# Two transformer-Mamba layers over sixteen pairs of sequences on one core: another order of the attention's maximum passes, joined LayerNorms and earlier row spreads

## The chip, the cores and the metric

The kernel runs on one core of a Trainium2 chip. The metric is the device time in microseconds of one execution, as a median of several. Engines are called PE (TensorE, the matmuls; PEld are its weight loads), VectorE or DVE, ACT (ScalarE), POOL (GpSimd) and SP (SyncE, which issues the DMAs here). Each engine takes its instructions in the order in which they are written; semaphores order the engines among each other.

## The reference

The input is 32 sequences of 256 tokens with 128 channels. Four blocks follow, each as `x = x + block(_layernorm(x))`; all but the last normalise once more inside, or add their own residual:

```python
x = x + _L0_attn_ref(_layernorm(x), ...)   # 16 heads of 8, rope, causal softmax
x = x + _L0_ffn_ref(_layernorm(x), ...)    # x' = x + attention(layernorm(x, ln1_w)) ; x' + moe(layernorm(x', ln2_w)), 8 experts, top 2
x = x + _L1_attn_ref(_layernorm(x), ...)   # Mamba: x' + W_out((scan + u * D) * silu(z)), on _layer_norm(x', ln_g, ln_b)
x = x + _L1_ffn_ref(_layernorm(x), ...)    # 16 experts, top 4

# inside the Mamba block
u, z = split(W_in @ xn); u = silu(conv4(u) + conv_b)
dt_in, Bm, Cm = split(W_x @ u)
dt = softplus(W_dt @ dt_in + dt_bias)
h = exp(dt * A) * h + dt * Bm * u          # 256 channels x 16 states, along the time
y = sum_n(h * Cm) + u * D
```

So in front of the second attention, of the second MoE's LayerNorm and of the Mamba projections a LayerNorm is applied to a LayerNorm's result.

## The kernel before

The sequences go through in 16 pairs of 2 x 256 = 512 tokens. A pair has a front half (both attentions) and a back half (first MoE, Mamba, second MoE). Each engine's program is a function `together(a, b)`, an order written out by hand, in which the steps of the front half of pair `a` stand between those of the back half of pair `b = a - 1`. It runs once with a front half alone, 15 times with both (a round), and once with a back half alone (the last round). `front(step, ...)` and `back(step, ...)` issue a step for the one or the other.

The back half: `up`, `down0` and `add0` are the eight experts of the first MoE; `stats_b`, `apply_b` two LayerNorms (POOL's `power` gives the reciprocal root between them); `nb_turn` transposes, `yn_copy` brings the result from PSUM; `project_in` makes u and z, `u_copy` and `convolve` follow, `silu_u`, `project_x` (B, C and the input of dt), `split_bc` (B and C in three bf16 parts), `project_dt`, softplus on ACT and VectorE, `dt_u`. Then 16 chunks (`chunks`: 8 groups g of two states, 2 halves d of the channels): `dt_b_u`, `scan`, `times_c` on VectorE, `decays` on ACT, `sum_y` on PE, which adds the scan into PSUM and frees the scan's buffer. A group needs four rows of B and C spread over the partitions: `spread_row(g, k)` on PE, `row_copy(g, k)` on ACT; k = 0, 1 are read by `dt_b_u`, k = 2, 3 by `times_c`. They share one PSUM buffer, so each spread waits for the copy before it. `finish_y`, `project_out`, `add_out`, a LayerNorm, `logits1` and the second MoE (`gate_up`, `load_gate_up`, `activate`, `down1`, `weigh1`, `add1`) end the half.

The front half, once for each attention: `x_turn`, `qk`, `v`; q and k are split in bf16 parts (`first_parts`, `rests`, `second_parts`, `third_parts`), written by SP's DMAs to a scratch tensor and read back stacked (`part_scratch`). A maximum step is `max_pass(a, s, g)` on PE, six for each sequence s, and `maximum(a, s, g)` on VectorE, which reduces the scores of that pass; two PSUM buffers take turns. `max_turn`, `first_part`, `second_part` and two small DMAs bring the maxima to the stacked q. `attend` makes the scores again, `exponent` on ACT takes the exponentials, PE multiplies with the values; `normalise` divides on VectorE.

Around the change PE's order is: `up(7)`, `down0(6)`, `max_pass(0, 0, 0)`, `down0(7)`, `max_pass(0, 0, 1)`, four more passes, `nb_turn`, one pass, `project_in` twice, and so on. In the chunk loop (`SCORES_AT`, `OUT_AT`, `NEXT_AT`) stand two attends in each of the first five chunks, the first attention's output in chunks 5 to 8 and the projections of the second attention in chunk 10. Behind the loop come `max_pass(1, 0, 0..3)`, then `project_out`; on VectorE two maxima, then `finish_y`.

Lines of the profile that are spoken of: L1022 `add0`, L863 and L871 the LayerNorm's statistics, L877 its application, L1615 `power`, L1060 `convolve`, L940 `maximum`, L516 and L518 `max_pass`, L1125 `dt_b_u`, L1099 `scan`, L703 `sum_y`, L679 `spread_row`, L1473 `row_copy`, L568 the first of the value products, L918 `rests` of the second attention, L421 and L430 SP's part DMAs, L1404 `xf_copy`, the first step of ACT in the back half.

## Time and profile before

| | us |
|---|---|
| median of 3 runs | 5369.25 (5358.85 to 5374.32) |
| the profiled execution, its own time | 5359.75 |
| its span, first to last instruction | 5357.9 |
| PE busy | 3859.4 (72%) |
| PE's weight loads busy | 2533.9 (47%) |
| VectorE busy | 3446.6 (64%) |
| ACT busy | 2102.8 (39%) |
| POOL busy | 625.7 (12%) |

Busy times are unions of the instructions' spans. Weight loads run beside matmuls. A share is a mean over the whole span, which holds stretches with different limits; idle time of an engine costs only where something waits for that engine. The granted clock is a share of PE's full speed: 1.00 is 2.4 GHz, 0.50 is 1.2 GHz, and what lies between is a mean over the stretch. Windows are given in us from the start of the span.

### The profile page before, as it was taken

What the parts mean: (1) busy time and instruction counts of PE and PEld (TensorE: products, weight loads), DVE (VectorE), ACT (ScalarE), POOL (GpSimd) and SP (SyncE); (2) the same over time, 40 slices, a digit from 0 to 9 for tenths busy, and PEclk for the clock granted to TensorE, in tenths of its full rate; (3) what the DMA queues carried; (4) which work ended last, traced back from release to release, by engine and by line L of the source; (5) the groups of instructions that cost most, each with busy time, mean ns of one, the idle gap of its engine ahead of it and who ended that gap; (6) DMA issues with size and microseconds to landing.
All of it is one profiled execution on the core that took longest, in us unless ns stands there. A gap on an engine that the chain in (4) does not pass through costs nothing.

```text
span 5357.9 us, 67772 instructions
## 1 busy us (share of the span) xinstructions
PE 3859.4 (72%) x23040; PEld 2533.9 (47%) x23040; DVE 3446.6 (64%) x6145; ACT 2102.8 (39%) x3731; POOL 625.7 (12%) x484
## 2 busy tenths in 40 slices
PE   3577768686677777768676777767777777686766
PEld 2444536354363544536445364543635445364533
DVE  2357576665757657576575756657576575766757
ACT  1243344433345343344433444333353433444343
POOL 0001102011020100102011020100201011020111
PEclk7688888887888878888887887877888888888878
DMA  3111111011111111110111110111110111101100
GB/s 84 28 29 28 29 29 25 9 28 32 27 30 17 16 30 28 30 29 12 22 28 32 27 30 3 28 32 27 30 22 12 30 28 30 29 16 16 28 3 3
DMA packets 82081, 135.90 MB, mean 25 GB/s; under 512 B 14202, under 2 KB 75794, under 8 KB 76946
## 3 DMA queue, kind: packets, MB, share of 16 engines
q1 hardware_dynamic: 81684, 130.87, 15.4%
q8 instruction: 217, 3.56, 0.3%
q14 instruction: 180, 1.47, 0.1%
HBM read 87.83 MB, written 42.99 MB: 24 GB/s over the span
## 4 chain that ended last, share of the span: by engine, by line
PE 36%; issue 36%; DVE 15%; ACT 7%; POOL 3%; DMA 2%; SPq 1%; DVEq 0%; ACTq 0%; POOLq 0%
PE ps_bb L749 5%; DVE sb_hst L1099 4%; PE ps_am L568 4%; PE ps_sc L518 3%; PE ps_bc L725 2%; PE ps_sc L516 2%; PE ps_bc L726 2%; PE ps_bc L727 2%; PE ps_sc L543 2%; ACT sb_tmp L1382 2%; PE ps_am L570 1%; POOL sb_parts L1620 1%; PE ps_sc L541 1%; PE ps_bc L695 1%; ACT sb_brow L1473 1%
## 5 line engine op out<-in xcount | busy, mean ns | idle before, releaser
L703 PE MATMUL ps_bc<-sb_hst,sb_ident 128*128 128x512 f32 x1024 | 618.2, 735 | 257.8 <-DVE sb_hst L1108 256.9
L940 DVE TENSOR_REDUCE sb_mx<-ps_sc 128x4 f32<-128x1024 f32 (+1 forms) x384 | 463.2, 1222 | 479.3 <-PE ps_sc L518 474.9
L516 PE MATMUL ps_sc<-sb_mask_qk,sb_identb 128*128 128x128 bf16 x2048 | 451.4, 274 | 400.1 <-DMA sb_ks<-part_scratch 298.9
L1099 DVE TENSOR_TENSOR_SCAN sb_hst<-sb_da,sb_dbu 128x1024 f32<-128x1024 f32 x256 | 598.9, 2339 | 0.0
L1382 ACT ACTIVATE sb_tmp<-ps_sc 128x768 f32<-128x768 f32 x512 | 410.7, 810 | 363.4 <-PE ps_sc L549 358.2
L516 PEld LDWEIGHTS ps_sc<-sb_mask_qk,sb_identb 128*128 128x128 bf16 x2048 | 257.2, 127 | 483.5 <-DMA sb_ks<-part_scratch 233.7
L1630 POOL TENSOR_TENSOR sb_nb_acc<-sb_nb_acc,sb_brow 128x512 f32<-128x512 f32 x256 | 335.4, 1310 | 1202.6 <-ACT sb_brow L1517 1202.6
L518 PE MATMUL ps_sc<-sb_ks,sb_qs 72*128 72x256 bf16 (+1 forms) x2048 | 473.0, 319 | 0.0
L703 PEld LDWEIGHTS ps_bc<-sb_hst,sb_ident 128*128 128x128 f32 x1024 | 212.2, 224 | 493.8 <-DVE sb_hst L1108 329.8
L1125 DVE TENSOR_TENSOR sb_dbu<-sb_brow,sb_u 128x1024 f32<-128x1024 f32 x256 | 314.2, 1232 | 202.2 <-ACT sb_brow L1473 200.4
L679 PE MATMUL ps_bb<-sb_bcp,sb_pick 96*128 96x512 bf16 x512 | 228.6, 447 | 232.8 <-ACT sb_x_yn L1473 135.0
L749 PE MATMUL ps_bb<-sb_down,sb_hst 128*128 128x128 f32 x2048 | 306.1, 295 | 119.0 <-DVE sb_hst L1191 106.3
L1483 ACT ACTIVATE sb_da<-sb_dt,sb_decay 128x510 f32<-128x510 f32 x512 | 338.7, 712 | 67.3 <-DVE sb_hst L1099 67.3
L568 PE MATMUL ps_am<-sb_tmp,sb_vaug 128*32 128x256 f32 x2048 | 334.8, 403 | 24.6 <-ACT sb_tmp L1382 13.8
L749 PEld LDWEIGHTS ps_bb<-sb_down,sb_hst 128*128 128x128 f32 x2048 | 260.9, 199 | 168.1 <-ACT sb_brow L1517 95.5
L1517 ACT ACTIVATE sb_brow<-ps_bb,sb_half_gates 128x128 f32<-128x128 f32 x1024 | 292.1, 369 | 116.1 <-PE ps_bb L749 116.1
L1022 DVE SCALAR_TENSOR_TENSOR sb_x_yn<-ps_bb,sb_ra_g,sb_x_yn 128x128 f32<-128x128 f32 x512 | 144.0, 344 | 238.7 <-PE ps_bb L646 238.7
L1176 DVE TENSOR_SCALAR sb_dbu<-ps_bc,sb_gu_bias 128x512 f32<-128x512 f32 x256 | 192.0, 750 | 139.7 <-PE ps_bc L727 137.6
L518 PEld LDWEIGHTS ps_sc<-sb_ks,sb_qs 72*128 72x128 bf16 x2048 | 259.9, 127 | 43.6 <-issue 5.0
L1191 DVE SCALAR_TENSOR_TENSOR sb_hst<-sb_dbu,sb_hst 128x512 f32<-128x512 f32 x256 | 189.1, 739 | 138.1 <-ACT sb_dbu L1506 108.2
L646 PE MATMUL ps_bb<-sb_w,sb_dbu 128*128 128x128 f32 x2048 | 275.5, 292 | 1.4 <-DVE sb_x_yn L1022 1.4
L679 PEld LDWEIGHTS ps_bb<-sb_bcp,sb_pick 96*128 96x128 bf16 x512 | 53.9, 105 | 469.6 <-ACT sb_x_yn L1473 163.4
(206 smaller groups left out, 7708.5 us busy)
## 6 DMA issues: line engine op xcount, KB each, us to landing
part_scratch<-sb_parts SPq DMA_DIRECT2D x288, 128.0 KB, 2.4
sb_qs<-part_scratch SPq DMA_DIRECT2D x128, 256.0 KB
sb_ks<-part_scratch SPq DMA_DIRECT2D x128, 256.0 KB
sb_xin<-in_x SPq DMA_DIRECT2D x16, 256.0 KB, 2.9
sb_qs<-part_scratch SPq DMA_DIRECT2D x32, 128.0 KB
sb_ks<-part_scratch SPq DMA_DIRECT2D x32, 128.0 KB
out_y<-sb_nb_acc SPq DMA_DIRECT2D x16, 256.0 KB, 2.4
sb_da<-in_w SPq DMA_DIRECT2D x1, 1024.0 KB
```

The costliest lines, as they stand in the source:

```text
L516: mm(dst[:, (j + 1) * n - P:(j + 1) * n], identb[:, :], mask_qk[:, :], start=True, stop=False, skip_group_check=True)
L518: last = mm(dst[:, j * n:(j + 1) * n], qs[0:KS, h, q0:q0 + P], ks[0:KS, h, s * S:s * S + n], start=False, stop=True, skip_group_check=True)
L568: mm(am.buf(bank)[rows, col:col + S], vaug[:, 2 * s, cols_v], prob[:, j * S:(j + 1) * S], start=True, stop=False, skip_group_check=True)
L703: last = mm(bc.buf("y")[:, d * T:(d + 1) * T], ident[:, :], hsr.buf(use)[:, j * T:(j + 1) * T], start=False, stop=(g == NCH - 1 and j == 1))
L749: last = mm(bb.buf(use)[:, t * P:(t + 1) * P], act_bufs[e % 2][:, t * P:(t + 1) * P], down[:, e, :], start=True, stop=True)
L940: V.tensor_reduce(mx[:, 2 * s + qt, h0:h0 + 2 * T // n], sc.buf(use).rearrange("p (h k) -> p h k", k=n), AX.X, ALU.max, negate=True).then_ ...
L1099: V.tensor_tensor_scan(hsr.buf(use), dar.buf(use), dbr.buf(use), 0.0, ALU.mult, ALU.add)\
L1125: V.tensor_tensor(dbr.buf(use).rearrange("p (j t) -> p j t", j=2), brow[:, g % 2, :, :], u[:, d, :].unsqueeze(1).to_broadcast([P, 2, T]), ...
L1382: A(pr.buf(use), sc.buf(use)[:, 0:768], ACT.Exp, scale=SCALE).then_inc(sc.sem_free(use), 1)
L1483: last = A(dar.buf(use)[:, j * T:(j + 1) * T].rearrange("p (s t) -> p s t", s=NSEQ)[:, :, 1:S], dt[:, d, :].rearrange("p (s t) -> p s t", ...
L1517: last = A(weighed[e % 2][:, t * P:(t + 1) * P], bb.buf(use)[:, t * P:(t + 1) * P], ACT.Copy, scale=half_gates[:, t, e:e + 1])
L1630: G(acc[:, :, :], acc[:, :, :], weighed[e % 2].rearrange("p (t c) -> p t c", c=C), ALU.add)\
```

## The change

Four things are moved or rewritten.

1. Maximum steps. Those of the first attention leave the first MoE and stand behind the back half's LayerNorm, z projection, `project_x`, `project_dt` and row spreads on PE, and between `convolve`, `split_bc`, softplus and `dt_u` on VectorE. Those of the second attention's first sequence stand behind `project_out` on PE; on VectorE `finish_y` comes first.
2. LayerNorms. Where one is applied to another's result, both are now computed from one set of statistics: `statistics_twice` works out the second variance from the first, one `power` takes both, `apply_twice` writes the doubly normalised result first, the other after it.
3. Rows. `ROWS_FIRST` and `ROWS_AT` spread each row one chunk or two earlier; six rows stand ahead of the loop.
4. Softplus. ACT takes the absolute value straight from PSUM, VectorE makes max(x + bias, 0) from PSUM (`softplus_x`) instead of an ACT pass and part of a later VectorE instruction. `start_y` moves ahead of the row spreads. `NEXT_AT` goes from 10 to 8.

```diff
-OUT_AT, NEXT_AT = 5, 10
+OUT_AT, NEXT_AT = 5, 8
-ROWS = 4
+ROWS_FIRST = [(0, k) for k in range(4)] + [(1, 0), (1, 1)]
+ROWS_AT = [[(g + 1 + d, k) for k in ((0, 1) if d else (2, 3)) if g + 1 + d < NCH] for g in range(NCH) for d in range(ND)]
...
 # PE, together
                     back(down0, e)
                     if e == 0:
                         front(v, 0)
-                    if e >= E0 - 2:
-                        front(max_pass, 0, 0, e - (E0 - 2))
-
-                for g in (2, 3, 4, 5):
-                    front(max_pass, 0, 0, g)
-                back(nb_turn, "ynT", norm_b, 1)
-                front(max_pass, 0, 1, 0)
+
+                back(nb_turn, "ynT", norm_b, 0)
                 back(project_in, "u", 0)
                 back(project_in, "z", DIN)
-                front(max_pass, 0, 1, 1)
+                for g in range(4):
+                    front(max_pass, 0, 0, g)
+                back(project_x)
+                for g in (4, 5):
+                    front(max_pass, 0, 0, g)
+                back(project_dt)
+                for g in (0, 1):
+                    front(max_pass, 0, 1, g)
                 front(max_turn, 0, 0)
-                back(project_x)
+                back(start_y)
                 for g in (2, 3):
-                    front(max_pass, 0, 1, g)
-                back(project_dt)
-                for g in (4, 5):
                     front(max_pass, 0, 1, g)
                 back(spread_row, 0, 0)
                 back(spread_row, 0, 1)
+                for g in (4, 5):
+                    front(max_pass, 0, 1, g)
                 front(max_turn, 0, 1)
                 back(spread_row, 0, 2)
-                front(attend, 0, 0, 0)
                 back(spread_row, 0, 3)
-                back(start_y)
-                for g in range(1, 6):
+                for g in range(6):
                     front(attend, 0, 0, g)
+                    if 1 <= g <= 2:
+                        back(spread_row, 1, g - 1)
 
                 for c, (g, d) in enumerate(chunks):
-                    if g + 1 < NCH:
-                        back(spread_row, g + 1, 2 * d)
+                    for row in ROWS_AT[c][:1]:
+                        back(spread_row, *row)
...
+                back(project_out)
                 for g in range(4):
                     front(max_pass, 1, 0, g)
-                back(project_out)
-                front(max_pass, 1, 0, 4)
                 back(nb_turn, "yhT", norm_b, 2)
-                front(max_pass, 1, 0, 5)
+                for g in (4, 5):
+                    front(max_pass, 1, 0, g)
...
 # VectorE
+            def statistics_twice(it, steps, src, stats, mv, ve, var):
...
+                steps.note(V.tensor_scalar(ve[:, 0, :], mv[:, :, 1], EPS, None, ALU.add))
+                dve.wait_ge(*steps.now(it))
+                steps.note(V.reciprocal(ve[:, 1, :], ve[:, 0, :]))
+                dve.wait_ge(*steps.now(it))
+                steps.note(V.tensor_tensor(ve[:, 1, :], ve[:, 1, :], mv[:, :, 1], ALU.mult))
+                dve.wait_ge(*steps.now(it))
+                V.tensor_scalar(ve[:, 1, :], ve[:, 1, :], EPS, None, ALU.add).then_inc(var.sem, 1)
+
+            def apply_twice(it, k, steps, src, once, twice, mv, rstd, rstd_s, norm):
+
+                dve.wait_ge(*rstd_s.at(it, k + 1))
+                steps.note(V.tensor_tensor(rstd[:, 1, :], rstd[:, 1, :], rstd[:, 0, :], ALU.mult))
+                dve.wait_ge(*steps.now(it))
+                for n, dst in ((1, twice), (0, once)):
+                    for t in range(NT):
+                        last = V.tensor_scalar(dst[:, t, :], src[:, t, :], mv[:, t, 0:1], rstd[:, n, t:t + 1],
+                                               ALU.subtract, ALU.mult)
+                    last.then_inc(norm.sem, 1)
...
+            def softplus_x(it):
+
+                dve.wait_ge(*bc.filled(it, "dt"))
+                for d in range(ND):
+                    dve.wait_ge(*spa_ready.at(it, d + 1))
+                    last = V.tensor_scalar(sp_x[:, d * T:(d + 1) * T], bc.buf("dt")[:, d * T:(d + 1) * T],
+                                           dt_bias[:, d:d + 1], 0.0, ALU.add, ALU.max)
+                last.then_inc(bc.sem_free("dt"), 1)
...
 # VectorE, together
-                    if e >= E0 - 2:
-                        front(maximum, 0, 0, e - (E0 - 2))
...
+                back(statistics_twice, dve_b, x2, st_b, mv_b, ve_b, var_b)
+                back(apply_twice, 0, dve_b, x2, xl, nb, mv_b, rstd_b, rstd_s_b, norm_b)
                 back(convolve)
-                front(maximum, 0, 1, 1)
+                for g in range(4):
+                    front(maximum, 0, 0, g)
+                back(split_bc)
+                for g in (4, 5):
+                    front(maximum, 0, 0, g)
+                back(softplus_x)
+                for g in (0, 1):
+                    front(maximum, 0, 1, g)
+                back(softplus_w)
                 front(second_part, 0, 0)
...
+                back(softplus)
+                for g in (2, 3, 4, 5):
+                    front(maximum, 0, 1, g)
+                back(dt_u)
+                back(dt_b_u, 0)
                 front(second_part, 0, 1)
...
-                for g in range(2):
+                back(finish_y)
+                front(maximum, 1, 0, 0)
+                back(add_out)
+                back(stats_b, 1, xl)
+                front(maximum, 1, 0, 1)
+                back(apply_b, 1, xl, nb)
+                for g in (2, 3, 4, 5):
                     front(maximum, 1, 0, g)
-                back(finish_y)
...
 # ACT, softplus_exp and together
-                    last = A(sp_x[:, d * T:(d + 1) * T], bc.buf("dt")[:, d * T:(d + 1) * T], ACT.Identity,
-                             bias=dt_bias[:, d:d + 1])
...
+                    A(sp_e[:, d * T:(d + 1) * T], bc.buf("dt")[:, d * T:(d + 1) * T], ACT.Abs,
+                      bias=dt_bias[:, d:d + 1]).then_inc(spa_ready.sem, 1)
+                act.wait_ge(*spa_ready.at(it, ND))
                 A(sp_e, sp_e, ACT.Exp, scale=-1.0).then_inc(spe_ready.sem, 1)
...
+                back(split_bc)
+                back(softplus_exp)
                 front(first_part, 0, 0)
-                back(split_bc)
+                back(softplus_ln)
                 back(row_copy, 0, 0)
                 back(row_copy, 0, 1)
-                back(softplus_exp)
+                back(decays, 0, 0)
                 front(first_part, 0, 1)
...
                 front(exponent, 0, 0, 1)
-                back(decays, 0, 0)
+                back(row_copy, 1, 0)
```

## Rows read from the trace of the kernel before

**Rows 1.** Costliest groups of the whole run: busy, mean ns, idle before, releaser

```profile
L940 DVE TENSOR_REDUCE sb_mx<-ps_sc 128x4 f32<-128x1024 f32 (+1 forms) x384 | 463.2, 1222 | 479.3 <-PE ps_sc L518 474.9
L516 PE MATMUL ps_sc<-sb_mask_qk,sb_identb 128*128 128x128 bf16 x2048 | 451.4, 274 | 400.1 <-DMA sb_ks<-part_scratch 298.9
...
L1125 DVE TENSOR_TENSOR sb_dbu<-sb_brow,sb_u 128x1024 f32<-128x1024 f32 x256 | 314.2, 1232 | 202.2 <-ACT sb_brow L1473 200.4
...
L1176 DVE TENSOR_SCALAR sb_dbu<-ps_bc,sb_gu_bias 128x512 f32<-128x512 f32 x256 | 192.0, 750 | 139.7 <-PE ps_bc L727 137.6
```

**Rows 2.** Line L1404: ns min/median/max, first and last start in us

```profile
L1404 ACT ACTIVATE sb_x_yn<-ps_bb,sb_ln x16: 687/687/688, 250.9 to 5116.9; 128x512 f32<-128x512 f32 x16
```

**Rows 3.** Stretches of one round: us; PE, PEld, DVE, ACT, POOL busy; PEclk, DMA, GB/s

```profile
2235.70:2251.90 16.20, 5.68 (x40) 5.34 (x40) 2.38 (x7) 0.00 (x0) 0.00 (x0) 0.58 0.36 42
2251.90:2266.50 14.60, 8.16 (x59) 5.80 (x56) 11.83 (x34) 1.82 (x3) 3.30 (x3) 0.77 0.00 1
2266.50:2301.10 34.60, 23.28 (x128) 12.53 (x128) 20.92 (x25) 20.11 (x27) 0.00 (x0) 0.70 0.04 10
2301.10:2344.40 43.30, 36.09 (x264) 20.17 (x263) 29.57 (x28) 26.94 (x42) 0.00 (x0) 0.96 0.00 1
2344.40:2399.80 55.40, 34.55 (x80) 12.66 (x78) 51.20 (x63) 24.00 (x40) 7.18 (x4) 0.82 0.39 59
2399.80:2423.60 23.80, 14.65 (x98) 11.55 (x99) 13.27 (x25) 1.08 (x2) 1.01 (x1) 0.80 0.10 11
```

**Rows 4.** Timeline of that round, VectorE: start, us, instruction [idle before, releaser]

```profile
2311.26 1.23 DVE L1125 TENSOR_TENSOR sb_dbu<-sb_brow,sb_u 128x1024 f32<-128x1024 f32 x1 [4.55 <-ACT sb_brow L1473]
...
2374.18 0.69 DVE L918 TENSOR_TENSOR sb_tmp<-ps_sc,sb_parts 128x512 f32<-128x512 f32 x1 [1.71 <-ACT sb_parts L1362]
...
2388.27 1.23 DVE L1125 TENSOR_TENSOR sb_dbu<-sb_brow,sb_u 128x1024 f32<-128x1024 f32 x1 [1.32 <-ACT sb_brow L1473]
...
2408.70 2.50 DVE L940 TENSOR_REDUCE sb_mx<-ps_sc 128x4 f32<-128x1024 f32 x2 [7.59 <-PE ps_sc L518]
```

**Rows 5.** Timeline of that round, PE

```profile
2246.22 0.29 PE L516 MATMUL ps_sc<-sb_mask_qk,sb_identb 128*128 128x128 bf16 x1 [11.67 <-DMA sb_ks<-part_scratch]
...
2263.19 2.21 PE L657 MATMUL ps_bc<-sb_x_yn,sb_win 128*128 128x512 f32 x4
...
2298.21 0.63 PE L568 MATMUL ps_am<-sb_tmp,sb_vaug 128*32 128x256 f32 x4
...
2299.67 0.63 PE L568 MATMUL ps_am<-sb_tmp,sb_vaug 128*32 128x256 f32 x4
...
2407.20 0.29 PE L516 MATMUL ps_sc<-sb_mask_qk,sb_identb 128*128 128x128 bf16 x1 [4.06 <-DMA sb_ks<-part_scratch]
```

**Rows 6.** Timeline of that round, SP's queue: the second attention's first part DMAs

```profile
2374.17 3.79 SPq L421 DMA_DIRECT2D part_scratch<-sb_parts  x6
```

**Rows 7.** Stretches of the last round, a back half alone; columns as in rows 3

```profile
5150.80:5154.20 3.40, 2.02 (x16) 1.86 (x16) 1.12 (x5) 0.00 (x0) 0.00 (x0) 1.00 0.00 0
5154.20:5168.70 14.50, 4.91 (x9) 1.90 (x9) 5.10 (x30) 1.85 (x3) 3.29 (x3) 0.64 0.00 1
5168.70:5199.50 30.80, 15.31 (x22) 4.22 (x22) 14.43 (x17) 19.72 (x25) 0.00 (x0) 0.67 0.00 0
...
5274.40:5290.00 15.60, 7.04 (x33) 5.17 (x34) 6.41 (x19) 1.08 (x2) 1.02 (x1) 0.83 0.00 0
```

**Rows 8.** Timeline of the last round: VectorE, POOL and PE around its two LayerNorms

```profile
5155.57 0.17 DVE L871 TENSOR_SCALAR sb_ve_b<-sb_mv_b 128x4 f32<-128x4 f32 x1
5155.82 1.02 POOL L1615 TENSOR_TENSOR sb_rstd_b<-sb_ve_b,sb_minus_half 128x4 f32<-128x4 f32 x1 [38.76 <-DVE sb_ve_b L871]
...
5159.60 1.01 POOL L1615 TENSOR_TENSOR sb_rstd_b<-sb_ve_b,sb_minus_half 128x4 f32<-128x4 f32 x1 [2.76 <-DVE sb_ve_b L871]
...
5161.84 1.27 POOL L1652 TENSOR_TENSOR sb_xl<-sb_x_yn,sb_xl 128x512 f32<-128x512 f32 x1 [1.23 <-DVE sb_nb_acc L877]
...
5163.80 3.78 PE L657 MATMUL ps_bc<-sb_x_yn,sb_win 128*128 128x512 f32 x4 [0.87 <-ACT sb_x_yn L1420]
```

More of the change, by code:

```diff
@@ L304, in build_program @@
         bb = ring("bb", [ps_bb[:, :]],
-                  ["xfT", "router0"] + [("down0", e) for e in range(E0)] + ["ynT", "dbc"] + [("row", g, k) for g in range(NCH) for k in range(ROWS)]
+                  ["xfT", "router0"] + [("down0", e) for e in range(E0)] + ["ynT", "dbc"] + [("row", g, k) for g, k in ROWS_FIRST + [row for rows in ROWS_AT for row in rows]]
                   + ["out", "yhT", "router1", "gT", "bias"] + [("down1", e) for e in range(E1)])
@@ L1291, in together @@
                         front(take_values, 1)
-                for g in range(2):
-                    front(maximum, 1, 0, g)
-                back(finish_y)
-                for g in (2, 3):
-                    front(maximum, 1, 0, g)
-                back(add_out)
-                back(stats_b, 2, xl)
-                front(maximum, 1, 0, 4)
-                back(apply_b, 2, xl, nb)
-                front(maximum, 1, 0, 5)
+                back(finish_y)
[5 more added lines that the diff above has]
+                for g in (2, 3, 4, 5):
+                    front(maximum, 1, 0, g)
                 back(split_x, "yhT", yhl_ready)
@@ L1559, in together @@
                         back(decays, *chunks[c + 1])
-                    if g + 1 < NCH:
-                        back(row_copy, g + 1, 2 * d)
+                    for row in ROWS_AT[c][:1]:
+                        back(row_copy, *row)
                     for n in SCORES_AT[c]:
                         front(exponent, 0, n // (H // 2), n % (H // 2))
-                    if g + 1 < NCH:
-                        back(row_copy, g + 1, 2 * d + 1)
+                    for row in ROWS_AT[c][1:]:
+                        back(row_copy, *row)
                     if c == OUT_AT:
@@ L1661, in together @@
                 back(power_b, 0)
[L1662 removed]
                 back(base)
                 front(power_a, 1)
[L1666 removed]
                 front(third_parts, 1)
[L1669 removed]
+                back(power_b, 1)
                 for e in range(E1):
```

97 lines of the change are left out of this document (39 added, 58 removed).

## The prediction

> **What bounds the kernel now.** I read the groups of the page first, for engines that wait at the same line all through the run: VectorE's score maxima (L940) have 474.9 us of idle time before them, put down to PE's score passes, and those (L516) 298.9 us put down to the DMAs that bring the stacked q and k parts; VectorE's L1125 has 200.4 us put down to ACT's row copies [rows 1]. Then the length of a round: L1404 stands once in each, 16 times from 250.9 to 5116.9, so 15 rounds with both pairs take 324.4 us each; one round with a front half alone lies before, one with a back half alone behind [rows 2]. Then one round by stretches [rows 3], which I number: 1 from the seventh expert of the first MoE to the end of the eighth (16.2 us), 2 from there to the convolution (14.6), 3 to the first scan (34.6), 4 to the seventh scan (43.3), 5 to the end of the last scan (55.4), 6 to the router's logits (23.8). The rest of the round, 136.2 of its 324.1, is the second MoE and the first seven experts of the first, which the change leaves alone. No engine is full in any stretch but 4 (PE 36.1 of 43.3) and 5 (VectorE 51.2 of 55.4). So order and waits are the bound. The last round, without a front half, shows what the back half costs when nothing is mixed in [rows 7].
>
> **Stretch 1, a wait taken off PE's queue.** The first score pass stands between the last two experts of the first MoE. PE reaches it, waits 11.67 us for the stacking DMA, and the eighth expert is queued behind it [rows 5]. In the last round, with nothing between, the same step takes 3.40 us [rows 7]. After the change nothing stands between either: 16.2 becomes 3.4. The DMA does not get faster; it lands at 2246.2 [rows 5]. The new place of the pass is behind the z projection: 2235.7 + 3.4 + 11.5 (stretch 2, below) + 3.8 for that projection at PE's low clock, 2254.4. It has 8 us to spare, so the back half's LayerNorm and projections hide it; if they were gone the whole wait would return.
>
> **Stretch 2, joined norms.** In the last round it takes 14.50 with two norms one after the other [rows 7]. From the first POOL power to the second are 5159.60 - 5155.82 = 3.78 us: that round trip goes [rows 8]. Four small operations come (reciprocal, two multiplications, an addition), 0.17 each as L871 [rows 8] and about 0.03 between: 0.8. The normalised xl is now written behind nb, beside PE. The power runs on twice the columns: for four columns it takes 1.02 [rows 8], so 1.02 to 2.04; I take the lower end, since POOL's add of 512 columns (L1652) takes 1.27 [rows 8]. Sum 14.5 - 3.8 + 0.8 = 11.5. PE's clock is part of this: the u projection took 2.21 us in the round [rows 5], with score passes ahead of it, and 3.78 in the last round [rows 8], where PE had come from idling and was granted 0.64 over the stretch [rows 7]. The passes leave, PE idles while VectorE normalises, and so I take 3.78; with 2.21 the stretch is 9.9. Range 9.9 to 12.5. The Trainium skill (TensorE: Matmul & The Clock Gate, Part 1, What's actually happening) speaks against the change here: the default state of the array is throttled, "and activity releases the throttle", so matmuls taken out of the stretch cost the projections behind them. By that rule it is 11.5, without it 9.9; the two rows agree with it.
>
> **Stretch 3, where the maxima go.** Before, VectorE works 20.92 of 34.6 us here, with five maxima [rows 3]. After, all twelve of the first attention stand here: seven more at 1.22 [rows 1] are 8.5. Softplus moves its bias step to VectorE, two halves of 512 from PSUM at 0.75 as L1176 [rows 1], 1.5; ACT loses a pass, which is hidden. VectorE's work becomes 31.0. The new waits that I find by following the two queues: PE's project_x stands behind four score passes, the last two of which wait for the first two maxima, which wait for the convolution; so ACT's split comes some 2.2 us after VectorE has done its four maxima. The passes for the fifth maximum of the second sequence stand behind two row spreads, each with an ACT copy: 1.2. About 1.1 more at softplus, where VectorE waits for ACT. Sum 35.5. Behind softplus_x's wait for ACT's Abs are queued two maxima, and PE's passes behind those; but Abs is done before VectorE has finished the two maxima ahead. start_y now stands early, so dt_u does not wait for it. Bounds: 31.0 (work alone) to 30.8 + 12 x 1.22 = 45.4, the last round's stretch [rows 7] with every maximum added. I stay near the low end, as 13.7 of the 34.6 us before are idle [rows 3].
>
> **Stretch 4, rows ahead.** Before, VectorE idles 13.7 of 43.3 us [rows 3], in waits like the 4.55 for ACT's row copy [rows 4]. Rows two chunks ahead take that wait from VectorE, but PE was already busy 36.1 of 43.3 [rows 3]. And it gets more: two attends that had run ahead of the first scan now fall behind it, at 2299.67 - 2298.21 = 1.46 each [rows 5], 2.9 in all. 36.1 + 2.9 = 39.0, and 2.5 for the first exponentials, which stand behind the decays, and for PE waiting in turn. 41.5; bounds 39.0 and 43.3 + 2.9 = 46.2. Most of the 13.7 does not come back, since PE's sums release the scan's buffers.
>
> **Stretch 5.** The waits of 1.71 and 1.32 [rows 4] go, with rows ahead and the second attention's projections at chunk 8; joined norms save about 0.5 (statistics of some 1.5 go, small operations of some 1.0 come). 55.4 - 3.5 = 51.9. Bounds 51.2 (the work [rows 3]) and 54.
>
> **Stretch 6.** VectorE waits 7.59 us for a score pass [rows 4], PE 4.06 for the DMA before it [rows 5]; finish_y is queued behind. The DMAs are issued from 2374.17 [rows 6] and have landed at 2407.20 [rows 5], 33.0 us. At chunk 8 they start two chunks, some 9.2 us, earlier (ten chunks with their extras fill 51.2 [rows 3], 4.6 each); without the 1.3 of waiting that now lies between, they land about at the end of the last scan, and the first pass asks some 6 us later. Alone the stretch takes 15.60 [rows 7]. Of six maxima the one queued ahead of add_out delays it by 2.3 (it waits for a pass behind project_out), the second covers POOL's power, the other four delay the logits by 1.1. Sum 19.0; bounds 15.6 and 15.6 + 6 x 1.22 = 22.9.
>
> **The sum.** 3.4 + 11.5 + 35.5 + 41.5 + 51.9 + 19.0 = 162.8 against 187.9 [rows 3]: 25.1 us a round, 15 rounds, 377. The first and last round gain the joined norm, 3 each; other gains there I leave out. The profiled execution takes 5359.75, 9.5 under the median of 5369.25; 5359.75 - 383 = 4976.75, on the scale of the median 4986. I forecast 4985 us, own range 4900 to 5065.
>
> **Rivals.** A, the maxima lie on the path: stretch 3 takes 45.4. For it: VectorE runs in order, and each back step now stands behind two to four maxima. Against: ACT and PE need the same time between those steps. 9.9 a round more, 149: 5134.
> B, more comes back: stretch 3 at 31.5, 2 at 9.9, 4 at 39.5, 6 at 17.5, together 9.1 a round: 4848. For it: the idle time is there; against: PE's low clock in 2 and 3.
> C, the second attention's DMAs are not early enough: then the one maximum ahead of add_out holds it as before, and stretch 6 stays at 23.8: 4.8 a round, 5057. Against: 6 us to spare.
> D, slower: PE falls to its low level in stretch 4. It was granted 0.96 there [rows 3]; at 1.2 GHz the 39.0 us of PE become 39.0 x 0.96 / 0.5 = 75, stretch 4 some 33 longer, the round 8 longer than before: 5490. It decides once stretch 4 takes 25 us more, a granted clock near 0.6, as stretch 2 in the last round has [rows 7]. Against: PE is denser there than before. (The same section of the Trainium skill is its reason.)
>
> **How the numbers follow.** Forecast 0.66, A 0.15, B 0.09, C 0.05, D 0.04; 0.01 that losses just cancel. The range 4890 to 5135 takes in the forecast's own, A and C, and leaves B and D out. Faster by over 0.3% (about what a measurement of this kernel can tell from no change): 0.95; within 0.3%: 0.01; slower: 0.04.
>
> **What would show it.** The round, by L1404, near 299 us. Right if: the eighth expert follows the seventh within 3.5 us and no score pass of the first attention waits for a DMA; two norms with one power in 11 to 12 us; first scan about 35 us after the convolution; PE full, VectorE waiting for it, up to the seventh scan; add_out within some 10 us of the last scan. Wrong if VectorE idles much in stretch 3, if the first pass in stretch 6 still waits for a DMA, or if the clock in stretch 4 is far under 0.9.

## The result, and the profile after

The changed kernel takes 5034.92 us (median of 4 runs, 5032.79 to 5036.03) against 5366.72 for the kernel before it in the same comparison: ratio 0.9373, 95% interval 0.9353 to 0.9393. The profiled execution takes 5032.79, 327 less than the one of before; 383 were forecast.

Lines of the changed kernel that stand below: L973 `maximum`, L518 and L520 `max_pass`, L659 `project_in`, L1105 `split_bc` on VectorE, L1115 and L1122 softplus on VectorE, L1141 `scan`, L1167 `dt_b_u`, L1498 `row_copy`, L705 `sum_y`, L1176 `finish_y`, L714 `project_out`, L990 `normalise`, L597 and L1000 an attention's output. In the other kernels they differ by a few lines.

First the round, by ACT's step that stands once in each, now at L1432 (as [rows 2]): ns min/median/max, first and last start in us. (4800.8 - 248.8) / 15 = 303.5 us, 20.9 less a round.

```profile
L1432 ACT ACTIVATE sb_x_yn<-ps_bb,sb_ln x16: 687/688/688, 248.8 to 4800.8; 128x512 f32<-128x512 f32 x16
```

Then the groups of the whole run, as [rows 1]: busy, mean ns, idle before, releaser.

```profile
L973 DVE TENSOR_REDUCE sb_mx<-ps_sc 128x4 f32<-128x1024 f32 (+1 forms) x384 | 459.3, 1220 | 194.3 <-PE ps_sc L520 191.7
L518 PE MATMUL ps_sc<-sb_mask_qk,sb_identb 128*128 128x128 bf16 x2048 | 408.4, 260 | 195.9 <-DVE sb_mx L973 109.9
...
L1167 DVE TENSOR_TENSOR sb_dbu<-sb_brow,sb_u 128x1024 f32<-128x1024 f32 x256 | 315.3, 1232 | 6.1 <-ACT sb_brow L1498 4.3
```

The maxima's idle time fell from 479 to 194 us, the score passes no longer name the DMA as what ends most of theirs, and the 200 us for ACT's row copies are gone. Now the six stretches of one round, as [rows 3] (us; PE, PEld, DVE, ACT, POOL busy; PEclk, DMA, GB/s):

```profile
2106.10:2109.40 3.30, 2.05 (x16) 1.86 (x16) 1.13 (x5) 0.00 (x0) 0.00 (x0) 1.00 0.92 99
2109.40:2121.60 12.20, 4.89 (x9) 1.89 (x9) 4.25 (x23) 1.84 (x3) 2.91 (x2) 0.58 0.20 22
2121.60:2157.00 35.40, 26.67 (x168) 15.50 (x168) 30.09 (x33) 18.45 (x25) 0.00 (x0) 0.77 0.01 2
2157.00:2196.40 39.40, 37.68 (x292) 21.54 (x289) 29.89 (x27) 27.77 (x42) 0.00 (x0) 0.94 0.03 9
2196.40:2250.90 54.50, 33.30 (x84) 13.06 (x83) 50.39 (x56) 24.15 (x40) 5.89 (x3) 0.87 0.44 65
2250.90:2273.80 22.90, 17.09 (x100) 12.79 (x100) 13.22 (x26) 1.09 (x2) 1.01 (x1) 0.65 0.00 1
```

3.3 + 12.2 + 35.4 + 39.4 + 54.5 + 22.9 = 167.7, against 187.9 of before and 162.8 of the forecast. PE is all but full in stretch 4, VectorE in 5. And the same of the last round, a back half alone, as [rows 7]:

```profile
4833.06:4836.46 3.40, 2.02 (x16) 1.86 (x16) 1.13 (x4) 0.00 (x0) 0.00 (x0) 1.00 0.00 0
4836.46:4848.60 12.14, 4.91 (x9) 1.91 (x9) 4.26 (x23) 1.85 (x3) 2.91 (x2) 0.58 0.00 0
4848.60:4873.60 25.00, 12.81 (x20) 3.53 (x20) 15.88 (x20) 15.87 (x19) 0.00 (x0) 0.75 0.00 0
4944.13:4962.90 18.77, 10.66 (x34) 7.11 (x34) 6.38 (x19) 1.08 (x2) 1.02 (x1) 0.59 0.00 0
```

Its third stretch fell from 30.8 to 25.0 although no maximum ever stood in it, and its last one rose from 15.6 to 18.8 with the same work, at a granted clock of 0.59 instead of 0.83.

This table holds the means of the 15 mixed rounds of each kernel that follows, in us, from the same marks as the windows; "rest" is the second MoE and the first seven experts of the first (its granted clock is 0.86 in the mean where it takes 136.0, and 0.89 where it takes 133.8), and the time is the median of the runs. The kernel before took 5366.72, 5364.33, 5370.33 and 5369.89 in the four comparisons.

| kernel | 1 | 2 | 3 | 4 | 5 | 6 | rest | round | time |
|---|---|---|---|---|---|---|---|---|---|
| before | 16.22 | 14.71 | 34.77 | 43.24 | 55.93 | 23.71 | 135.83 | 324.40 | 5366.72 |
| changed | 3.28 | 12.20 | 35.39 | 39.47 | 54.69 | 22.58 | 135.86 | 303.46 | 5034.92 |
| pass_back | 16.13 | 12.20 | 33.41 | 40.62 | 55.21 | 19.46 | 133.80 | 310.83 | 5144.32 |
| rows_back | 3.28 | 11.91 | 35.15 | 47.20 | 58.39 | 19.70 | 135.12 | 310.75 | 5145.99 |
| norms_back | 3.28 | 14.52 | 35.11 | 39.94 | 54.93 | 19.40 | 134.30 | 301.50 | 5005.95 |
| softplus_back | 3.28 | 12.20 | 34.60 | 39.71 | 54.85 | 19.69 | 136.03 | 300.36 | 4984.59 |
| warm_tail | 3.28 | 11.98 | 35.21 | 39.43 | 55.49 | 19.79 | 133.91 | 299.09 | 4967.81 |
| shift | 3.28 | 12.17 | 35.67 | 39.26 | 54.60 | 22.62 | 135.97 | 303.55 | 5033.04 |
| next10 | 3.28 | 12.08 | 35.34 | 39.45 | 56.49 | 22.10 | 135.03 | 303.78 | 5006.45 |
| out6 | 3.28 | 12.02 | 35.24 | 38.60 | 53.69 | 19.66 | 134.55 | 297.04 | 4936.55 |
| warm_head | 3.28 | 11.21 | 35.42 | 39.71 | 54.81 | 19.88 | 134.83 | 299.14 | 4968.93 |
| best1 | 3.28 | 11.90 | 34.44 | 38.80 | 53.80 | 19.68 | 135.18 | 297.07 | 4936.62 |
| best2 | 3.28 | 11.94 | 34.46 | 36.22 | 56.00 | 19.78 | 135.31 | 296.99 | 4935.92 |
| best3 | 3.28 | 11.91 | 34.44 | 38.81 | 53.83 | 19.79 | 135.05 | 297.11 | 4938.91 |

### The profile page after: what moved, and what is told of

It reads as the page before. It is cut to its first block, busy times and chain, and to the rows that moved or that the text cites. A ratio compares the mean times of both kernels' runs of the same rounds, so it can differ in the third digit from the quotient of the medians.

```text
span 5031.0 us, 67750 instructions
## 1 busy us (share of the span) xinstructions
PE 3834.2 (76%) x23040; PEld 2502.7 (50%) x23040; DVE 3439.6 (68%) x5985; ACT 2091.8 (42%) x3715; POOL 599.1 (12%) x452
## 3 DMA queue, kind: packets, MB, share of 16 engines
q14 instruction: 180, 1.47, 0.1%
## 4 chain that ended last, share of the span: by engine, by line
PE 52%; DVE 20%; issue 18%; ACT 6%; POOL 2%; DMA 1%; SPq 1%; DVEq 0%; POOLq 0%; ACTq 0%
PE ps_bc L705 8%; PE ps_am L570 5%; PE ps_bb L751 5%; DVE sb_hst L1141 5%; PE ps_sc L520 3%; DVE sb_mx L973 2%; PE ps_bc L727 2%; PE ps_sc L518 2%; PE ps_bc L729 2%; PE ps_bc L728 2%; PE ps_sc L545 2%; PE ps_am L572 2%; PE ps_bb L681 2%; DVE sb_dbu L1167 2%; DVE sb_hst L1150 2%
## 5 line engine op out<-in xcount | busy, mean ns | idle before, releaser
L705 PE MATMUL ps_bc<-sb_hst,sb_ident 128*128 128x512 f32 x1024 | 608.6, 725 | 243.7 <-DVE sb_hst L1150 243.7
L1141 DVE TENSOR_TENSOR_SCAN sb_hst<-sb_da,sb_dbu 128x1024 f32<-128x1024 f32 x256 | 598.3, 2337 | 5.0 <-ACT sb_da L1508 2.9
L973 DVE TENSOR_REDUCE sb_mx<-ps_sc 128x4 f32<-128x1024 f32 (+1 forms) x384 | 459.3, 1220 | 194.3 <-PE ps_sc L520 191.7
L518 PE MATMUL ps_sc<-sb_mask_qk,sb_identb 128*128 128x128 bf16 x2048 | 408.4, 260 | 195.9 <-DVE sb_mx L973 109.9
L705 PEld LDWEIGHTS ps_bc<-sb_hst,sb_ident 128*128 128x128 f32 x1024 | 208.9, 220 | 482.9 <-DVE sb_hst L1150 323.6
L520 PE MATMUL ps_sc<-sb_ks,sb_qs 72*128 72x256 bf16 (+1 forms) x2048 | 422.6, 296 | 0.0
L518 PEld LDWEIGHTS ps_sc<-sb_mask_qk,sb_identb 128*128 128x128 bf16 x2048 | 242.9, 120 | 274.6 <-DVE sb_mx L973 146.0
L1167 DVE TENSOR_TENSOR sb_dbu<-sb_brow,sb_u 128x1024 f32<-128x1024 f32 x256 | 315.3, 1232 | 6.1 <-ACT sb_brow L1498 4.3
L681 PE MATMUL ps_bb<-sb_bcp,sb_pick 96*128 96x512 bf16 x512 | 210.2, 411 | 124.8 <-ACT sb_brow L1498 63.5
L648 PE MATMUL ps_bb<-sb_w,sb_dbu 128*128 128x128 f32 x2048 | 257.4, 279 | 19.8 <-DVE sb_x_yn L1055 19.8
L520 PEld LDWEIGHTS ps_sc<-sb_ks,sb_qs 72*128 72x128 bf16 x2048 | 245.2, 120 | 44.0 <-issue 15.9
L648 PEld LDWEIGHTS ps_bb<-sb_w,sb_dbu 128*128 128x128 f32 x2048 | 240.7, 191 | 47.4 <-DVE sb_x_yn L1055 37.4
```

The lines of the kernel that those rows point to most:

```text
L518: mm(dst[:, (j + 1) * n - P:(j + 1) * n], identb[:, :], mask_qk[:, :], start=True, stop=False, skip_group_check=True)
L520: last = mm(dst[:, j * n:(j + 1) * n], qs[0:KS, h, q0:q0 + P], ks[0:KS, h, s * S:s * S + n], start=False, stop=True, skip_group_check=True)
L648: last = mm(bb.buf(use)[:, t * P:(t + 1) * P], hid[:, f * T + t * P:f * T + (t + 1) * P], w2[:, 2 * e + f, :], start=(f == 0), stop=(f == 1))
L705: last = mm(bc.buf("y")[:, d * T:(d + 1) * T], ident[:, :], hsr.buf(use)[:, j * T:(j + 1) * T], start=False, stop=(g == NCH - 1 and j == 1))
L973: V.tensor_reduce(mx[:, 2 * s + qt, h0:h0 + 2 * T // n], sc.buf(use).rearrange("p (h k) -> p h k", k=n), AX.X, ALU.max, negate=True).then_ ...
L1141: V.tensor_tensor_scan(hsr.buf(use), dar.buf(use), dbr.buf(use), 0.0, ALU.mult, ALU.add)\
```

## The experiments

**Parts undone, one at a time.** First a pass and its maximum put back between the last two experts:

```diff
                     back(down0, e)
...
+                    if e == E0 - 2:
+                        front(max_pass, 0, 0, 0)
...
                     back(add0, e)
...
+                    if e == E0 - 2:
+                        front(maximum, 0, 0, 0)
...
```

> The changed kernel, with one thing undone: the first score pass of the first attention stands again ahead of the eighth expert of the first MoE, and its maximum behind the seventh. My theory: most of the gain is this one wait, so stretch 1 (seventh to eighth expert) goes from 3.3 us back to about 16, PE waiting some 11.5 us for the stacking DMA; stretch 3, one maximum poorer, gives back about 1. The round grows by 11 to 13 us, the time to 5200 to 5230. Rival: the wait had only been slack, and the later stretches absorb it: under 5 us a round, below 5110.

Measured 5144.32 (ratio 0.9579, 0.955 to 0.9607): 109 us back, of which the rows show the cause at the place forecast. PE's timeline of pass_back, between the two experts:

```profile
2162.63 0.29 PE L518 MATMUL ps_sc<-sb_mask_qk,sb_identb 128*128 128x128 bf16 x1 [11.71 <-DMA sb_ks<-part_scratch]
```

11.71 us, as the 11.67 of [rows 5], and stretch 1 is back at 16.1: + 12.85 a round. Yet the time grew by 7.4 a round, not 12.85, since stretch 3 has a maximum less (- 2.0, against 1.7 more in 4 and 5), stretch 6 fell by 3.1 and the rest by 2.1: the sum, 5144, lies between the expectation and its rival, though stretches 1 to 5 alone grew by the 11 to 13 us that were expected. That stretch 6 should fall was in no theory; it is the question from here on.

Rows and their copies in the order of before, one chunk ahead:

```diff
-ROWS_FIRST = [(0, k) for k in range(4)] + [(1, 0), (1, 1)]
-ROWS_AT = [[(g + 1 + d, k) for k in ((0, 1) if d else (2, 3)) if g + 1 + d < NCH] for g in range(NCH) for d in range(ND)]
+ROWS_FIRST = [(0, k) for k in range(4)]
+ROWS_AT = [[(g + 1, k) for k in ((2, 3) if d else (0, 1)) if g + 1 < NCH] for g in range(NCH) for d in range(ND)]
...
```

> The changed kernel, with the order of the row spreads as it was: four rows ahead of the chunk loop, the others one chunk ahead of their use. My theory: PE is what bounds stretch 4 (first to seventh scan), so rows ahead are worth little there: VectorE's waits for row copies come back, but PE's sum stays; stretch 4 grows by 2 to 4 us, stretch 5 by about 1; the time is 5080 to 5110. Rival: rows ahead are what took away all of VectorE's 13.7 us of waiting: 10 us or more a round, 5185. Second rival: nothing changes, 5035.

Measured 5145.99 (0.9579, 0.955 to 0.9608), between the two theories. Stretches 4 and 5 grow by 7.7 and 3.7, 11.4 a round or 171 us, more than expected; stretch 6 falls by 2.9 and gives 43 back. VectorE's timeline of rows_back shows the wait for the row copy with its price of before [rows 4], one of five that take 13.1 us of its round, where the round of before has four with 13.0:

```profile
2218.60 1.23 DVE L1165 TENSOR_TENSOR sb_dbu<-sb_brow,sb_u 128x1024 f32<-128x1024 f32 x1 [4.55 <-ACT sb_brow L1496]
```

Part of the 3.7 in stretch 5 may be PE's clock, which was granted 0.73 there instead of 0.87; the last round, with no front half, grows by 5.7 in the same two stretches (29.0 and 47.2 for 28.0 and 42.5).

The back half's two norms one after the other again, each with its power:

```diff
-                back(statistics_twice, dve_b, x2, st_b, mv_b, ve_b, var_b)
-                back(apply_twice, 0, dve_b, x2, xl, nb, mv_b, rstd_b, rstd_s_b, norm_b)
+                back(stats_b, 0, x2)
+                back(apply_b, 0, x2, xl)
...
+                back(stats_b, 1, xl)
+                back(apply_b, 1, xl, nb)
...
```

> The changed kernel, with the back half's two LayerNorms ahead of the Mamba projections computed one after the other again, two POOL powers of four columns instead of one of eight. My theory: the round trip of 3.78 us comes back, four small operations of some 0.2 each and 0.63 of the longer power go: stretch 2 grows by 2.3 to 2.5 us, the time by 36, to 5071. Rival: POOL's or VectorE's time here was hidden behind PE's transposition, no change, 5035.

Measured 5005.95 (0.9321, 0.9294 to 0.9349): faster than the changed kernel by 29 us, where 36 more were expected. The expected loss is there, stretch 2 took 14.52 instead of 12.20, 35 us in all; stretch 6 took 19.40 instead of 22.58, which is 48 less, and the rest 1.6 less, 23.

The softplus's bias step back on ACT:

```diff
-                    A(sp_e[:, d * T:(d + 1) * T], bc.buf("dt")[:, d * T:(d + 1) * T], ACT.Abs,
-                      bias=dt_bias[:, d:d + 1]).then_inc(spa_ready.sem, 1)
...
+                    last = A(sp_x[:, d * T:(d + 1) * T], bc.buf("dt")[:, d * T:(d + 1) * T], ACT.Identity,
+                             bias=dt_bias[:, d:d + 1])
...
+                act_steps.note(A(sp_e, sp_x, ACT.Abs))
...
-                back(softplus_x)
...
```

> The changed kernel, with softplus as it was: ACT adds the bias from PSUM and takes the absolute value in a second pass, VectorE takes the maximum inside a later instruction. The order of the steps stays that of the changed kernel. My theory: stretch 3 is bound by VectorE's work and maxima, so ACT's extra pass of 1.06 us is covered by them and VectorE saves the 1.4 us of its new step: between 1.4 us less and 1 us more a round, 5015 to 5050. Rival: stretch 3 is the back half's own chain with the maxima beside it: the pass and its wait come on the path, 2 us or more a round, 5065.

Measured 4984.59 (0.9281, 0.9253 to 0.9308): 50 us faster, so the expectation fell in the total. In stretch 3 it held: in the mixed rounds that is 0.8 shorter, where VectorE has two instructions of 0.7 less (PE's clock was granted 0.83 there instead of 0.77, so how much of it is VectorE's work is open); in the last round, where VectorE waits for ACT, it is 1.1 longer (26.1 for 25.0). The larger part is again stretch 6: 19.69.

**Why stretch 6 takes 22.8 or 19.7.** PE's timeline of the changed kernel from the last scan on (start, us, instruction, in brackets the idle time before it and what ended it):

```profile
2252.28 3.78 PE L705 MATMUL ps_bc<-sb_hst,sb_ident 128*128 128x512 f32 x4 [0.95 <-DVE sb_hst L1150]
2257.54 3.39 PE L714 MATMUL ps_bb<-sb_wout,sb_y 128*128 128x128 f32 x16 [1.48 <-DVE sb_y L1176]
```

VectorE's beside it:

```profile
2256.18 1.23 DVE L1176 TENSOR_TENSOR sb_y<-ps_bc,sb_upad 128x1024 f32<-128x1024 f32 x1 [3.96 <-PE ps_bc L705]
2261.64 1.23 DVE L973 TENSOR_REDUCE sb_mx<-ps_sc 128x4 f32<-128x1024 f32 x1 [4.23 <-PE ps_sc L520]
```

and VectorE's of softplus_back at the same place:

```profile
2238.94 1.23 DVE L1176 TENSOR_TENSOR sb_y<-ps_bc,sb_upad 128x1024 f32<-128x1024 f32 x1 [2.17 <-PE ps_bc L705]
2243.06 1.23 DVE L973 TENSOR_REDUCE sb_mx<-ps_sc 128x4 f32<-128x1024 f32 x1 [2.89 <-PE ps_sc L520]
```

The order is the same and no wait is for a DMA; finish_y (L1176) waits 3.96 instead of 2.17 for the last sum, the maximum 4.23 instead of 2.89 for the passes behind project_out: (3.96 - 2.17) + (4.23 - 2.89) = 3.13, the whole difference. The matmuls take twice as long: PE was granted half its speed. Three experiments ask whether that is all.

Matmuls that serve nothing, ahead of the last sums, to keep PE busy (`warm` issues n of 128x512 into a free bank):

```diff
+WARM_AT = [0] * 9 + [3] * 4 + [8] * 3
...
+                    if c > NEXT_AT:
+                        front(warm, ("v", 1), WARM_AT[c])
                     back(sum_y, c)
```

> The changed kernel plus matmuls whose result nobody reads, into a free PSUM bank, ahead of the last seven sum_y of the loop, only in the rounds with both halves. In the changed kernel stretch 6 takes 22.8 us with finish_y 5.2 us behind the last scan, at a granted clock of 0.50 in its first 8 us; in the four kernels of the first set it takes 19.4 to 19.7 with finish_y 3.4 behind, at 1.00. If the clock alone makes the difference, a busier PE keeps it high: stretch 6 at 19.4 to 19.7, 15 x 3.1 = 47 us less, about 4988. If it is the order of the steps that holds stretch 6 up, or if the added matmuls delay the sums in PE's queue, it stays at 22.8 or grows: 5035 or more.

Measured 4967.81 (0.9251, 0.9231 to 0.9272): 67 us less by more work. First 8 us of stretch 6, us, PE busy, PEclk, DMA, GB/s; the changed kernel in its seventh and its first round:

```profile
2250.90:2258.90 8.00, 5.57 (x11) 0.50 0.01 2
...
434.70:442.70 8.00, 5.37 (x36) 1.00 0.00 0
```

warm_tail:

```profile
2228.90:2236.90 8.00, 6.52 (x44) 1.00 0.01 2
```

softplus_back:

```profile
2235.50:2243.50 8.00, 5.18 (x36) 1.00 0.01 2
```

and shift:

```profile
2252.80:2260.80 8.00, 5.57 (x11) 0.50 0.01 2
```

Where it reads 0.50, stretch 6 takes 22.8; where it reads 1.00, it takes 19.1 to 19.8. Over all mixed rounds of the changed kernel and its variants it takes 22.3 to 22.8 at 0.50 and 19.1 to 20.0 at 0.88 or more, next10's rounds apart (below). The changed kernel shows both: its first round has 19.1, at the full level, the 14 others 22.8. Its last round, a back half alone, takes 18.8 at 0.50; the same steps in warm_tail and out6 take 15.6 at 1.00. So the kernel's order does not hold stretch 6 up, PE's clock there does. That the busier PE brought the full level is not shown: the four undoings, which add no matmul there, read 0.93 to 1.00 as well, and so does warm_tail's last round, which has none of the added ones. Of the 67 us, 15 x 2.8 = 42 are stretch 6 and 15 x 1.95 = 29 the rest of the round; stretch 5 gave 12 back.

A microsecond of VectorE's time before the first scan, twelve memsets of two columns:

```diff
...
+                if a is not None:
+                    for k in range(12):
+                        V.memset(spare[:, 2 * k:2 * k + 2], 0.0)
                 back(dt_u)
```

> The changed kernel plus twelve tiny memsets on VectorE ahead of dt_u, about a microsecond of work that serves nothing, only in the rounds with both halves. If stretch 6 was slow in the changed kernel only because a stretch of low clock happens to lie on its first 8 us, moving the rest of the round by a microsecond can move it off: stretch 6 at 19.7, some 3.1 less, against 1 more in stretch 3, about 5035 - 15 x 2.1 = 5003. If the two faster kernels of the first set were faster for what they changed (softplus on ScalarE, two norms apart), the memsets only add: 5035 + 15 = 5050, and stretch 6 stays at 22.8.

Measured 5033.04 (0.9372, 0.9351 to 0.9392): no difference. It moved nothing: stretch 3 grew by 0.28 and stretch 4 shrank by 0.21, since VectorE waits for PE at the first normalisation anyway. Both numbers (5003 and 5050) missed; as a test of where the low level falls it says nothing.

PE kept busy in stretch 2, twenty idle matmuls while VectorE normalises:

```diff
...
+                if b is not None:
+                    front(warm, ("v", 0), 20)
                 back(nb_turn, "ynT", norm_b, 0)
```

> The changed kernel plus twenty matmuls whose result nobody reads, on PE behind the eighth expert, while VectorE does the joined norms, only in the rounds with both halves. The prediction costed stretch 2 with the u projection at 3.78 us, as PE comes from idling, and at 2.21 had it been busy. If PE's idling is what makes it 3.78, it falls to about 2 and stretch 2 from 12.2 to 10.5: 15 x 1.7 = 25, 5010, less if stretch 6 moves to the full clock as well (by up to 47). If the clock has to do with something else, u stays at 3.78 and the time at 5035 or more.

Measured 4968.93 (0.9258, 0.9231 to 0.9284), 66 less. PE's timeline of warm_head:

```profile
2087.60 4.79 PE L759 MATMUL ps_am<-sb_w1h 128*128 128x512 f32 x20
...
2095.88 3.19 PE L659 MATMUL ps_bc<-sb_x_yn,sb_win 128*128 128x512 f32 x4 [0.87 <-ACT sb_x_yn L1456]
```

The u projection takes 3.19, not 3.78 and not 2.2: the idle matmuls end 3.5 us before it begins, PE idles for 2.8 of these, and the granted clock over the projection is 0.60, so part of it runs at the low level. Stretch 2 falls by 1.0 of the 1.7 expected, 15 us; another 41 are stretch 6, which fell to 19.9 in the mean although the idle matmuls stand some 140 us ahead of it. Two of its 15 rounds (22.3 and 22.8) and the last one (18.8) still have the low level there.

**Where the second attention and the output stand.** The second attention's projections back at chunk 10:

```diff
-OUT_AT, NEXT_AT = 5, 8
+OUT_AT, NEXT_AT = 5, 10
```

> The changed kernel with the second attention's LayerNorm turn and projections back at chunk 10 instead of 8. The prediction gave the early start 6 us of cover. Two chunks are 9.2 us, so the DMAs that stack the parts land some 3 us after the first score pass asks: finish_y does not wait for them any more (it stands ahead of the maxima now), add_out does: stretch 6 some 3 us longer, 15 x 3 = 45, 5080, less whatever the clock gives back (0 to 47): 5035 to 5080. The rival, that only the order (project_out ahead of the passes, finish_y ahead of the maxima) brought the gain of stretch 6: no change but for the clock, 4988 to 5035, and no DMA wait at the score pass.

Its five runs spread from 4999.15 to 5036.76, median 5006.45 (0.9316, 0.9295 to 0.9337); the profiled one is the longest of them. In it eight rounds have finish_y 3.6 to 3.7 us behind the last scan and seven 5.1 to 5.2, stretch 6 at 21.2 to 21.7 and 22.8. PE's timeline in one of the eight:

```profile
2264.22 0.23 PE L518 MATMUL ps_sc<-sb_mask_qk,sb_identb 128*128 128x128 bf16 x1 [1.44 <-DMA sb_ks<-part_scratch]
```

The wait for the DMA that the changed kernel doesn't have is there in all eight, 1.4 to 1.9 us, not 3; in the other seven PE is late by itself and no pass waits. So starting two chunks later, by the prediction's 9.2 us, uses up the spare and 1.4 more: the spare was some 7.8 us, by estimate, where the prediction had 6. Those rounds take 55.3 in stretch 5 and 21.5 in stretch 6, some 2.3 more than softplus_back, which has the full level there. The number fell within the rival's 4988 to 5035, but the wait that the rival rules out is there. That the median is under the changed kernel's goes with the clock: the four shorter runs were granted 0.849 to 0.858 in the mean, the profiled one 0.842; their rounds were not traced. So chunk 8 is early enough, and part of stretch 6's gain rests on it, not on the order alone. The order itself (project_out ahead of the passes, finish_y ahead of the maxima) was not undone in any run.

Output and projections one chunk later each:

```diff
-OUT_AT, NEXT_AT = 5, 8
+OUT_AT, NEXT_AT = 6, 9
```

> The changed kernel with the first attention's output at chunk 6 and the second's projections at chunk 9, one chunk later each. In stretch 4 and 5 of the changed kernel VectorE waits 1.7 us (last values) and 1.95 us (output projection) for PE, which is full up to the seventh scan. If these waits come of PE lagging behind only there, a chunk more lets it catch up: 2 to 3 us a round less, about 5000, and the DMAs of the second attention are still there in time. If PE is the bound over the whole of it, the waits move and the time stays: 5035, or less by 47 at most if stretch 6 falls at the full clock.

Measured 4936.55 (0.9193, 0.9174 to 0.9213), 98 less than the changed kernel, more than expected. VectorE's waits in stretches 4 and 5, in us, times, longest; first the changed kernel's:

```profile
DVE sb_recip L990 <- PE ps_sc L583: 8.4, 2, 6.7
DVE sb_x L1000 <- PE ps_am L597: 1.9, 1, 1.9
DVE sb_tmp L951 <- ACT sb_parts L1390: 1.1, 2, 0.9
DVE sb_dbu L1167 <- ACT sb_brow L1498: 0.3, 1, 0.3
DVE sb_hst L1141 <- ACT sb_da L1508: 0.2, 1, 0.2
```

then out6's:

```profile
DVE sb_recip L990 <- PE ps_sc L583: 6.6, 1, 6.6
DVE sb_hst L1141 <- ACT sb_da L1508: 1.7, 2, 1.5
DVE sb_tmp L951 <- ACT sb_parts L1390: 1.7, 2, 1.5
DVE sb_dbu L1167 <- ACT sb_brow L1498: 0.3, 1, 0.3
```

Two of the three waits for PE are gone, 3.7 us, and 2.1 of other waits came: 1.9 less in stretches 4 and 5, 28 us of the 98. Stretch 6 at the full level is 44, the rest of the round 20.

**Put together.** best1 is softplus_back with out6; best2 has the last ten attends over six chunks besides (`[[6], [7, 8], [9, 10], [11, 12], [13, 14], [15]]`); best3 is best1 with the idle matmuls ahead of the last six sums.

> The changed kernel with two things together: the first attention's output at chunk 6 and the second's projections at chunk 9 (4937 by itself), and softplus's bias step on ScalarE as before the change (4985 by itself). If the 0.8 us that the latter took off stretch 3 is VectorE's work there, it adds: 4937 - 15 x 0.8 + 1 for the last round = 4926. If it came of PE's clock (granted 0.83 against 0.77 in stretch 3), it need not: 4937.

> As best1, and the last ten attends of the first attention over six chunks (1, 2, 2, 2, 2, 1) instead of two in each of five. PE is full in stretch 4 (37.1 of 38.6 us with the output at chunk 6). If PE's total up to the seventh scan sets stretch 4, one attend less ahead of the first scan and one more in the sixth chunk change nothing: within 0.5 us a round of best1, 4920 to 4935. If PE's lateness at the first two chunks alone sets it, stretch 4 falls by about 1.5: 4905. If the later last values push the output projection behind, stretch 5 grows by as much: 4950.

> As best1, and the idle matmuls ahead of the last six sum_y. With the output at chunk 6 stretch 6 runs at 19.7 already, so the matmuls find nothing to win there: 4926 within 10. If they raise the clock of stretch 5 and of the second MoE as well (their stretches were 0.5 to 1.5 us shorter in some kernels), up to 20 less: 4906.

Measured 4936.62 (0.9198, 0.9172 to 0.9224), 4935.92 (0.9198, 0.9172 to 0.9224) and 4938.91 (0.9203, 0.9177 to 0.9229): all three equal out6, within 0.05%. In best1 stretch 3 is 0.8 shorter, as in softplus_back, and the rest of the round 0.6 longer, the last round 0.5. In best2 stretch 4 falls by 2.6 and PE's work in it by 2.3 (35.2 for 37.5), while VectorE's wait at the first normalisation stays at 6.8: so PE's work up to the seventh scan does set it, but the expectation was wrong that the spreading leaves that work as it is. Stretch 5 grows by 2.2, with the wait for the output projection back, 1.9: the time is that of the first theory by two changes that cancel. In best3 the idle matmuls find nothing left. out6, one line away from the changed kernel, is the simplest of those that beat both.

## Why the prediction was right, and where it was not

The sign, the stated range (4890 to 5135) and the forecast's own (4900 to 5065) held; the time was 50 us above the 4985. That stretch 6 alone makes 54 is partly luck: 10 us too little each in stretch 2 and in 4 and 5 together were made up for by 7 more gained in the first and last round and by the six stretches read of before, 0.7 us under their mean. Three of the signs were missed besides: the round is 303.5 for "near 299", the two norms take 12.2 for "11 to 12", and add_out begins 11.8 us behind the last scan for "some 10". By the steps:

- **Stretch 1**, 3.4 forecast, 3.28. Right, and pass_back shows its cause. The cover held: no score pass waits for a DMA now in the 15 mixed rounds. In the front half that runs alone, with nothing to cover them, two passes still wait, 64.9 us in all.
- **Stretch 2**, 11.5 forecast, 12.2. The step that was off is the power on twice the columns, which I took at its lower end:

```profile
2111.60 1.65 POOL L1642 TENSOR_TENSOR sb_rstd_b<-sb_ve_b,sb_minus_half 128x8 f32<-128x8 f32 x1 [23.63 <-DVE sb_ve_b L901]
...
2116.70 3.78 PE L659 MATMUL ps_bc<-sb_x_yn,sb_win 128*128 128x512 f32 x4 [0.87 <-ACT sb_x_yn L1448]
```

  1.65, in the middle between 1.02 and 2.04. The add of 512 columns was the wrong neighbour: another operation. The u projection took the 3.78 that I chose, and warm_head shows that PE's idling ahead of it is a cause.
- **Stretch 3**, 35.5 forecast, 35.4, VectorE's work 30.1 where 31.0 was forecast. The longest wait is the one forecast, for ACT's split, 3.46 where I had 2.2:

```profile
2135.59 0.68 DVE L1105 TENSOR_TENSOR sb_dtin<-ps_bb,sb_bcp 32x512 f32<-32x512 f32 x1 [3.46 <-ACT sb_bcp L1468]
```

  The other two forecast were 0.25 for the 1.2 at the fifth maximum and nothing for the 1.1 at softplus, and two of 0.69 and 0.42 came that were not in the sum: that it came out so near is in part luck. The bound for rival A was wrong: I added the maxima to the last round of before, and three moves to which I gave no price shorten that chain. In the last round of before, VectorE waits:

```profile
5188.98 0.69 DVE L1080 TENSOR_SCALAR sb_hst<-sb_dbu 128x1024 f32<-128x1024 f32 x1 [7.07 <-ACT sb_dbu L1455]
...
5195.99 1.23 DVE L1114 TENSOR_TENSOR sb_u<-sb_dt,sb_u 128x1024 f32<-128x1024 f32 x1 [2.53 <-PE ps_bc L695]
```

  and after:

```profile
4862.66 1.41 DVE L1115 TENSOR_SCALAR sb_dbu<-ps_bc,sb_dt_bias 128x512 f32<-128x512 f32 x2 [0.96 <-ACT sb_dbu L1477]
4865.53 0.69 DVE L1122 TENSOR_SCALAR sb_hst<-sb_dbu 128x1024 f32<-128x1024 f32 x1 [1.47 <-ACT sb_dbu L1480]
```

  ACT's row copies no longer stand ahead of its softplus steps, ACT has a pass less there, and on PE start_y stands ahead of the row spreads: 7.07 + 2.53 became 0.96 + 1.41 + 1.47, which is the 5.8 us of the back half's own chain. ACT's pass, which I had called hidden, is 1.1 of it by softplus_back; the other two moves were not undone. So the front half's steps, twelve maxima with 14.6 us of VectorE's time above all, lengthen the stretch by 35.4 - 25.0 = 10.4. Rival A's mechanism holds to some 70%; its 45.4 came from adding them to a chain that the change also shortens.
- **Stretches 4 and 5**, 93.4 forecast, 94.2. The waits for row copies went wholly (13.0 us in the round before, 0.3 now), and rows_back prices the step at 11.4 us a round, clock included. As forecast, most did not come back: PE's work took their place, 37.7 us of it in stretch 4 (39.0 forecast). The sum of the two stretches was right to 0.8 by luck; their split was not (39.5 and 54.7 for 41.5 and 51.9). The step that failed is stretch 5's 3.5 us of saved waits and norms: the wait of 1.32 went, but that of 1.71 left 0.91 and 0.17, and PE, full up to the seventh scan, brings a new one, 1.95 for the output projection, which out6 takes away.
- **Stretch 6**, 19.0 forecast, 22.8. This is the term that was mis-sized, 15 x 3.6 = 54 us. The mechanism was right: the DMA is there in time, finish_y is ahead of the maxima (5.2 us behind the last scan for 11.3), and at the full clock the stretch takes 19.1 to 19.8. I had started from the 15.60 of the last round, which ran at a granted clock of 0.83 [rows 7], and carried that clock over without saying so, though the same prediction weighed it in stretches 2 and 4; the last round of the changed kernel takes 18.8 with the same work, at 0.59. Rival C's 23.8 is near in number and wrong in cause: no pass waits for a DMA.
- **The rest.** I left out all but 3 us of the last round's gain; it was 241.0 - 230.2 = 10.8: the 5.8 above, 4.8 in stretch 5 and 2.3 in stretch 2, against 3.2 lost in stretch 6 to the clock; the remaining 1.1 lies in smaller differences.
- **Rival D** did not come: the granted clock in stretch 4 was 0.94. The rule of the Trainium skill that I weighed (TensorE: Matmul & The Clock Gate, Part 1, What's actually happening) bears on stretch 6 rather than on stretch 4, where I had looked for it: in stretch 4 PE works 37.7 of 39.4 us, and in the last 8 us of the loop 4.16, with 0.50 granted in the 8 us behind it. warm_tail's stretch 6 and warm_head's u projection (3.19 for 3.78) agree with it. It does not tell why the changed kernel's first round, softplus_back and norms_back have the full level in stretch 6 with no matmul more ahead of it.
